# Attention scores of all four token quads in one interleaved pass, with one maximum over both PSUM banks

## The diff under test

The score matmuls of both banks are issued in one pass, with the quad as the inner loop, so consecutive instructions go through quads 0, 1, 2, 3 (four row groups, banks 0, 0, 1, 1). TensorE's order becomes scores, turn_v, turn_vals in place of scores of bank 0, turn_vals, scores of bank 1, turn_v. VectorE takes one maximum over the 16 slots of both banks, then the two subtractions, and only then goes on to low_vals and add_tokens.

```diff
+        p_slots = psum[:, 0:2, :].rearrange("p b (g s) -> p (b g) s", s=SLOT)
...
-            def scores(t, b):
+            def scores(t):
                 pe.wait_ge(kT_done, t + 1)
                 if t == 0:
                     pe.wait_ge(dve_init, 1)
                 else:
-                    pe.wait_ge(shifted_done, 2 * t - 1 + b)
+                    pe.wait_ge(shifted_done, 2 * t)
                 for g in range(QH):
-                    for a in range(2):
-                        j = 2 * b + a
+
+                    for j in range(QUADS):
+                        a, b = j % 2, j // 2
                         last = pe.matmul(p_scores[64 * a:64 * a + TOKENS, b, g, 0:TOKENS],
...
-                scores(i, 0)
+                scores(i)
+                turn_v(i)
                 if i >= 1:
                     turn_vals(i - 1)
-                scores(i, 1)
-                turn_v(i)
                 if i + 1 < TILES:
                     qkv(i + 1)
...
                 if t >= 2:
-                    dve.wait_ge(pe_scores, 2 * (t - 1))
+                    dve.wait_ge(pe_scores, t - 1)
                     dve.wait_ge(pe_vT, t - 1)
...
+            def maxima(t):
+                dve.wait_ge(pe_scores, t + 1)
+                if t >= 1:
+                    dve.wait_ge(shifted_done, 2 * t)
+
+                dve.reduce_max(rmax[:, :, :].rearrange("p b g -> p (b g)"), p_slots[:, :, 0:TOKENS],
+                               AX_X).then_inc(max_done, 1)
+
             def shift(t, b):
                 n = 2 * t + b
-                dve.wait_ge(pe_scores, n + 1)
+                if b == 0:
+                    dve.wait_ge(max_done, t + 1)
                 if n >= 2:
-                    dve.wait_ge(shifted_done, n - 1)
                     dve.wait_ge(probs_done, n - 1)
-                s = p_scores[:, b, :, 0:TOKENS]
-                dve.reduce_max(rmax[:, b], s, AX_X).then_inc(max_done, 1)
-                dve.wait_ge(max_done, n + 1)
                 m = rmax[:, b, :].unsqueeze(2).to_broadcast([P, QH, TOKENS])
-                dve.tensor_tensor(shifted[:, b].rearrange("p i (g s) -> p (i g) s", s=TOKENS), s, m,
-                                  ALU.subtract).then_inc(shifted_done, 1)
+                dve.tensor_tensor(shifted[:, b].rearrange("p i (g s) -> p (i g) s", s=TOKENS),
+                                  p_scores[:, b, :, 0:TOKENS], m, ALU.subtract).then_inc(shifted_done, 1)
...
+                maxima(i)
                 shift(i, 0)
+                shift(i, 1)
                 if i >= 1:
                     low_vals(i - 1)
                 if 2 <= i and i + 2 < TILES:
                     add_tokens(i + 2)
-                shift(i, 1)
                 if i + 1 < TILES:
                     add_bqkv(i + 1)
```

## What the kernel has to compute

```python
def _L0_attn_ref(x, Wqkv, bqkv, Wo, bo):
    HEADS = 16
    B, S, D = x.shape
    H = HEADS
    hd = D // H
    qkv = x @ Wqkv.T + bqkv
    qkv = qkv.reshape(B, H, S, 3 * hd)
    q, k, v = jnp.split(qkv, 3, axis=-1)
    scores = jnp.einsum('bhsd,bhtd->bhst', q, k) * (1.0 / math.sqrt(hd))
    attn = jax.nn.softmax(scores, axis=-1)
    vals = jnp.einsum('bhst,bhtd->bhsd', attn, v)
    vals = vals.reshape(B, S, D)
    return vals @ Wo.T + bo
...
h = _L0_tok_ref(x, L0_tok_W, L0_tok_b)
h = jnp.concatenate([jnp.broadcast_to(cls_tok, (h.shape[0], 1, h.shape[2])), h], axis=1)
h = h + _L0_attn_ref(_layernorm(h, axis=-1), L0_attn_Wqkv, L0_attn_bqkv, L0_attn_Wo, L0_attn_bo)
h = h + _L0_ffn_ref(_layernorm(h, axis=-1), L0_ffn_w1, L0_ffn_b1, L0_ffn_w2, L0_ffn_b2)
```

## The kernel as it stood

| | |
|---|---|
| time, median of 2 | 158.69 us (157.33 to 160.05) |
| the profiled execution's own time, its span | 156.43 us, 154.6 us |
| TensorE (PE), weight load (PEld) | 127.3 us (82%), 113.3 us (73%) |
| VectorE (DVE) | 95.0 us (61%) |
| ScalarE (ACT), GpSimd (POOL) | 49.5 us (32%), 43.1 us (28%) |
| granted TensorE clock, mean | 0.918 |
| score matmuls, L351 | 512 instructions, 15.0 us busy |
| maxima, L583 | 16 of 567 ns, 9.1 us busy |

### Profiler output for the unedited kernel

How to read it: one execution, slowest core, us unless ns; L and a number is a source line. 1 busy time by engine, 2 the same in 40 slices (tenths; PEclk the granted TensorE clock), 3 DMA queues, 4 the chain that set the end, 5 groups by cost and what they waited for, 6 DMA issues and landing times.

```text
span 154.6 us, 3945 instructions
## 1 busy us (share of the span) xinstructions
PE 127.3 (82%) x1626; PEld 113.3 (73%) x1626; DVE 95.0 (61%) x188; ACT 49.5 (32%) x97; POOL 43.1 (28%) x68
## 2 busy tenths in 40 slices
PE   0937829988699989988979998948988979979980
PEld 0607729888489869968968978838877859869880
DVE  3066657893974894997997788491668652530031
ACT  3561011224142271255254213221432445115510
POOL 8000375533223207615723102020001020350033
PEclk9999995986968996999995998796999999999998
DMA  4993803540000000000000000000000000030003
GB/s 128 358 358 93 340 0 79 175 180 0 4 0 2 4 4 0 4 0 2 4 0 4 0 4 0 0 8 0 4 0 4 0 4 0 0 105 1 4 10 96
DMA packets 3349, 7.67 MB, mean 50 GB/s; under 512 B 482, under 2 KB 1410, under 8 KB 3076
## 3 DMA queue, kind: packets, MB, share of 16 engines
q1 hardware_dynamic: 3332, 7.42, 14.3%
HBM read 6.60 MB, written 0.82 MB: 48 GB/s over the span
## 4 chain that ended last, share of the span: by engine, by line
PE 43%; DVE 23%; issue 19%; POOL 5%; DMA 4%; SPq 2%; ACT 1%; POOLq 1%; DVEq 0%
PE psum L273 12%; PE psum L275 10%; PE psum L274 10%; DMA stage_b<-in_wqkvt 4%; DVE xn L549 4%; PE psum L351 4%; POOL out_sb L848 3%; DVE att L594 3%; PE psum L367 2%; PE psum L396 2%; DVE kT L573 2%; DVE rmax L583 2%; PE psum L377 2%; DVE stats L614 1%; DVE h_bo L610 1%
## 5 line engine op out<-in xcount | busy, mean ns | idle before, releaser
L825 POOL TENSOR_SCALAR var_eps<-mv 100x1 f32<-100x1 f32 x16 | 5.0, 316 | 89.4 <-DVE mv L543 46.1
L273 PE MATMUL psum<-w_hi,x_hi 128*100 128x256 f32 x48 | 15.7, 326 | 3.4 <-ACT x_hi L697 3.4
L561 DVE TENSOR_TENSOR qkv_sb<-psum,bqkv_sb 128x768 f32<-128x768 f32 x8 | 7.7, 958 | 14.4 <-PE psum L275 14.4
L351 PEld LDWEIGHTS psum<-kT,qT 16*50 16x50 f32 x512 | 13.1, 122 | 3.5 <-issue 1.9
L351 PE MATMUL psum<-kT,qT 16*50 16x50 f32 x512 | 15.0, 208 | 0.8 <-DVE kT L573 0.8
L273 PE MATMUL psum<-wqkv_hi,xnT_hi 128*128 128x384 f32 x32 | 14.4, 450 | 1.3 <-DVE h L537 1.3
L274 PE MATMUL psum<-w_lo,x_hi 128*100 128x256 f32 x48 | 14.8, 309 | 0.0
L275 PE MATMUL psum<-w_hi,x_lo 128*100 128x256 f32 x48 | 14.8, 307 | 0.0
L273 PE MATMUL psum<-xn2T_hi,w_hi 128*128 128x400 f32 x32 | 12.0, 376 | 2.3 <-DVE xnT_lo L511 1.5
L275 PE MATMUL psum<-wqkv_hi,xnT_lo 128*128 128x384 f32 x32 | 13.8, 432 | 0.0
L756 ACT ACTIVATE hq<-psum,b_sb 128x400 fp8e4<-128x400 f32 x16 | 9.5, 594 | 13.3 <-PE psum L275 13.3
(11 more groups left out here) (86 smaller groups left out, 293.5 us busy)
## 6 DMA issues: line engine op xcount, KB each, us to landing
x_sb<-in_xt SPq DMA_DIRECT2D x8, 300.0 KB, 2.9
stage_a<-in_w1t SPq DMA_DIRECT2D x1, 1024.0 KB, 5.2
stage_b<-in_w2t SPq DMA_DIRECT2D x1, 1024.0 KB, 6.4
out<-out_sb SPq DMA_DIRECT2D x8, 100.0 KB
stage_a<-in_wt SPq DMA_DIRECT2D x3, 256.0 KB, 3.9
stage_b<-in_wqkvt SPq DMA_DIRECT2D x1, 768.0 KB, 6.4
wo_sb<-in_wot SPq DMA_DIRECT2D x1, 256.0 KB, 7.0
const_sb<-in_constants SPq DMA_DIRECT2D x1, 192.0 KB
```

The source lines that it names most:

```text
L273: pe.matmul(dst, lhsT[0], rhs[0], start=first, stop=False)
L351: last = pe.matmul(p_scores[64 * a:64 * a + TOKENS, b, g, 0:TOKENS], qT[32 * j:32 * j + HD, t % 2, TOKENS * g:TOKENS * (g + 1)], kT[32 * j ...
L561: dve.tensor_tensor(qkv_sb[:, t % 2].rearrange("p (n c) -> p n c", n=2), p_wide[:, :, 0:QKV // 2], bqkv_sb[:, :].rearrange("p (n c) -> p n ...
L825: pool.tensor_scalar(var_eps[:, norm, t % 2:t % 2 + 1], mv[:, norm, t % 2, 1:2], EPS, 0.0, ALU.add, ALU.add).then_inc(eps_done, 1)
```

## Measured

The edit cost 2.2% of the run time.

The changed kernel took 159.64 us (median of 11, 158.38 to 161.33); against the kernel before the ratio is 1.0225, with a 95% interval of 1.0161 to 1.029. So it is slower, by 2.25%; whether by more or by less than 2% is not settled. All executions of the kernel before spread from 155.33 to 165.04 us (median 160.17), longer where the granted clock of TensorE was lower (in a later series 156.33 us at a mean clock of 0.932 and 165.16 at 0.854). The ratio compares the fast executions of either kernel alone (155.33 to 157.33 us before, 158.38 to 160.43 after).

A forecast was written before the change was run, and what follows sets the result against it. VectorE was taken to bound iterations 2 to 5, with TensorE on the chain elsewhere. The terms +4.0 - 0.8 - 1.9 - 0.7 + 0.8 gave +1.4 us on 158.69, less a little: 159.9 us, range 157.0 to 163.5.

The forecast's parts named there:

- the mechanism on VectorE: Iterations 2 to 5: the whole maximum and both shifts ahead of h make it 1.0 us later.
- The scores: TensorE's 64 score instructions of a tile: four row groups bring them from 1.9 to about 1.1 us.
- nothing is made good: Iterations 2 to 5: VectorE runs without a gap from qkv_sb to the next tile, so h's delay lands fully, +4.0 us.
- The gain in iteration 1: Iteration 1: 32 scores and turn_v, formerly run after the wait for vals, both fit ahead of vals, -1.9 us.
- The gain in iteration 0: Iteration 0, with TensorE on the chain: 1.56 us of scores shrink, -0.8 us.
- Iteration 7: The projection, ahead of the probs transposes, must wait for valsT_lo behind both shifts, +0.8 us.
- Iteration 6: Iteration 6, where TensorE is on the chain: -0.7 us.
- The absolute number, 159.9: Whole kernel: +1.4 us on 158.69, less a little for VectorE's saved work, gives 159.9 us.

## Review

### Why the prediction failed in size

The forecast was 159.9 us on 158.69, 0.8% more; measured was 2.25% more. The direction was right and the size was not.

The main cause of the slowdown is the new order on VectorE: the whole maximum and both subtractions now stand ahead of the addition that writes h, the tile that TensorE's next qkv waits for. This order alone, put into the kernel before, made that kernel 7.2% slower (interval 6.5 to 8.0%). With VectorE put back in the changed kernel, which kept its new TensorE program, the time went from 159.19 to 156.61 us, level with the kernel before (ratio 0.9956, 0.9883 to 1.0029). The order acts in two ways. It delays h by 0.9 us in each of four iterations. And TensorE idles for 1.6 to 1.75 us instead of at most 0.43 in front of qkv, after which more of qkv ran at the 1.2 GHz level; filling that idle time with 12 transposes whose results nobody reads took the changed kernel from 159.19 to 156.46 us. The kernel before ran part of qkv at that level too, in three of the four iterations, so the clock costs the difference and not the whole fall. The new TensorE program by itself showed no clear gain either: with it alone changed, iterations 2 to 5 took 3.5 us more than before, and iterations 0, 1 and 6 together 4.6 less.

In what follows, att is VectorE's transpose of the attention output, with which its work of an iteration begins, and qkv_sb is the step in which it reads the finished qkv product; turn_v and turn_vals are TensorE's transposes of v and of the attention values.

The budget of the spans, cut at the starts of att (us against the trace of the kernel before, of 156.43 us; two traces of the changed kernel, of 160.82 and 157.72 us):

| part | forecast | first trace | second trace |
|---|---|---|---|
| start and iteration 0 | -0.8 | -2.95 | -2.87 |
| iteration 1 | -1.9 | -0.56 | -0.46 |
| iterations 2 to 5 | +4.0 | +7.04 | +5.19 |
| iteration 6 | -0.7 | -1.01 | -1.08 |
| iteration 7 | +0.8 | +1.74 | +0.44 |
| end | 0 | +0.14 | +0.08 |
| sum | +1.4 | +4.4 | +1.3 |

- Direction and the mechanism on VectorE: right. The forecast was that one maximum of 1.0 us and both subtractions ahead of h delay it by 1.0 us in iterations 2 to 5. The maximum took 0.98 us and att to h went from 3.28 to 4.18 us: 4 x 0.9 = 3.6 us in both traces.
- The scores: the gain came, and a little more than forecast. Going from two to four row groups brought the 64 instructions of a tile from 2 x 0.95 to 0.96 us; 1.1 was forecast. In part this is luck: the 1.1 was read off the attend products, whose four groups are four ranges of output partitions in one bank, not four row groups in two banks.
- The step that failed: the sum put iterations 2 to 5 at "nothing is made good: 4 x 1.0 = +4.0 us", and measured was +7.04 and +5.19. It counted the delay as if everything behind it kept its length. It didn't. From h to qkv_sb the four iterations took 15.79 us before and 18.28 and 16.52 after; from qkv_sb to the next att 20.56 before and 21.5 and 21.4 after. These 3.4 and 1.6 us are missing in the sum. They come with a lower granted clock: the stretch from h to qkv_sb is 2.92 us at clock 1.00 and 4.78 at 0.50, and with the idle time filled two of the four were back at 2.92 and 2.94. From qkv_sb to att nearly all of the difference lies in iteration 4, which took 4.89 us at clock 1.00 before, and 5.67 at 0.86 and 5.78 at 0.85 after. On this point the Trainium skill (TensorE: Matmul & The Clock Gate, "HAM oscillation — how this bites in real kernels") tells of a kernel in which TensorE waits for a transfer between bursts of products, falls back to the lower clock in that wait, and starts each next burst at it. The traces here agree in part: behind 1.75 us of idle time in iteration 3 the first qkv products started 0.32 us apart instead of 0.17, but behind 1.74 us in iteration 5 of the second trace they started 0.17 apart.
- The gain in iteration 1 was oversized, too: -1.9 was forecast, and -0.56 and -0.46 measured. From att to the start of qkv it saved 1.1 us (3.61 to 2.52), not 1.9: scores, turn_v and turn_vals ran at the low level there (the 64 scores took 1.64 us, not 0.96). And from there to qkv_sb it lost 0.5 (3.45 to 3.98), as more of qkv fell into the low level.
- The gain in iteration 0 was undersized, with -0.8 forecast: first qkv_sb to second took 8.83 us before and 6.71 after, -2.1 us. From the first score to the start of qkv 0.6 was saved (1.90 to 1.31); from there to qkv_sb 1.55 (3.93 to 2.38), since qkv of tile 1 ran at 0.32 us from product to product before and at 0.17 after, the clock this time in favour of the change. This is no accident of one trace: the four traces with TensorE's old program show 8.82 to 8.85 us there, the four with the new one 6.68 to 6.71. The other 0.84 us of this row (0.73 in the second trace) lie ahead of anything that the change touches.
- Iteration 7: the forecast was that the projection (the product with the output weights) waits for its last operand, valsT_lo, behind both subtractions, with valsT_lo 1.2 us later and the iteration 0.8 longer. From the start of the scores to valsT_lo it was 2.10 us before and 3.03 after, so +0.9; the whole iteration lost 0.44 us in the trace whose clock held there, 1.74 in the other. Iteration 6 was near: -0.7 forecast, -1.0 and -1.1 measured.
- The absolute number, 159.9, came near the measured 159.64 by luck: it stood on 158.69 us, the median of two executions of the kernel before, of 157.33 and 160.05, and those that the ratio rests on took 155.3 to 157.3.

Two things stay open. With the order alone changed, the span grew by 10.7 us: 4.5 by the later h, 2.8 between h and qkv_sb, 1.5 in iteration 1, whose qkv products all ran at the low level, and 1.9 in other places. A filler won back 4.1 us in all, but wasn't able to hold the clock in every iteration, so how the rest divides into clock and waiting isn't settled; nor is what makes the clock fall behind one gap and hold behind another of the same length. And merging the maxima was not tried without the new order; of the 0.9 us of delay the durations give it 0.98 - 0.56 = 0.4, and the second subtraction moved ahead the other 0.5.

### What to carry to other kernels

Before widening a step on an in-order engine, look for what stands behind it that another engine waits for: one merged maximum saved VectorE 1.3 us in all, and h came 4 x 0.9 = 3.6 us later, because it and both subtractions went ahead of a 0.41 us addition that released TensorE. A faster TensorE in a stage that VectorE bounds may buy nothing there and may cost: with only TensorE's program changed, it idled 1.25 us instead of at most 0.43 in front of qkv, and the four iterations took 53.0 us instead of 49.5 (a part of that is the changed place of turn_vals). So price a new wait of TensorE as the wait plus the difference of what follows at either clock level (here up to 4.78 - 2.92 = 1.9 us for twelve products), and compare traces iteration by iteration, with the granted clock of each beside it.

### What the runs showed of the hardware

Four row groups, 16 partitions used of each, writing two PSUM banks, doubled the rate of the small score products: 64 instructions in 0.96 us, against 32 in 0.95 for one call with two groups, or 64 in 1.56 where two such calls ran back to back (iteration 0). Less the 0.2 us that a single one lasts, that is a start every 12 ns against one every 24. In the kernel before, the two quads of a call lay in different row groups and wrote the same bank, at different partitions. The Trainium skill (TensorEngine Tiling (Array Packing), "Gotcha 1: PSUM Pressure") says that different row tiles can't access the same PSUM bank at the same time. The higher rate leaves open whether the second bank or the two further row groups gave it, and no run here takes them apart. A bank as such takes starts at the higher rate: the attend step put 32 instructions over four ranges of output partitions, all in one bank, through in 0.56 us.

Useless work on TensorE made a kernel faster: 48 transposes, twelve in each of four iterations (1.47 us where the clock held, 2.37 and 2.77 where it fell), took 2.7 us off the time. And the granted clock fell in gaps much like each other in some iterations and not in others: with 1.75 and 1.74 us of idle time before qkv in iterations 3 and 5, the second trace of the changed kernel shows a clock of 0.62 in the one and 1.00 in the other.
